# Row norms of a masked attention product: the sum over partition groups by a matmul with a fold matrix, or by sixteen small copies

## The chip, the core and the metric

The kernel runs on one core of a Trainium2 chip. The metric is the device time of one execution in microseconds. Five engines work side by side: TensorE (PE) multiplies matrices, VectorE (DVE), ScalarE (ACT) and GpSimd (POOL) work elementwise, SyncE (SP) issues the transfers. They order their work by semaphores. Times below are in us from the start of the profiled span, if nothing else is said.

## What is computed

For each of 8 batches, with x of 1024 x 256 and a 0/1 matrix adj of 1024 x 1024:

```python
q = jnp.einsum('bnd,ed->bne', x, Wq)
k = jnp.einsum('bnd,ed->bne', x, Wk)
v = jnp.einsum('bnd,ed->bne', x, Wv)
rel = adj.T[None, :, :] * jnp.einsum('bnd,bmd->bnm', q, k)
rel = rel / jnp.linalg.norm(rel, axis=2, keepdims=True)
out = layernorm(x + jnp.einsum('bnm,bmd->bnd', rel, v), axis=-1)
```

Each row n of rel is divided by its norm over m. The change concerns how these norms are summed up.

## The kernel before

The work goes in 16 units: unit u is one half (512 rows n) of one batch. q and k are folded into one product y = x (Wq^T Wk) for each unit, scores are y times x, and rel is kept transposed: a tile has 128 values of m on the partitions and the unit's 512 rows n as columns, so a unit has 8 tiles. The division by the norm is put off to the end of the unit, where rel has become zt (rel times x) and then the output (zt times Wv). For accuracy every operand is split into a high and a low part (`_hi`, `_lo`), and every product is three matmuls.

In a unit each of the 8 tiles goes through the same steps. TensorE computes the scores into one of four PSUM banks (`ring`); VectorE multiplies them by adj (`mask`, L720); ScalarE writes the high part `rel_hi` and then the square of the tile (L477, L534); VectorE subtracts for the low part `rel_lo` (`rel_split`, L703); GpSimd adds the squares of the 8 tiles up (`sqsum`, `add_square`, L647). TensorE then multiplies rel and x into the two banks `zt` (`rel_x`), of which ScalarE and VectorE make `zt_hi` and `zt_lo`, and after that come the projections by Wv into `fin` (`finish`).

A unit's sums of squares are finished in the following unit, among that unit's own steps: in unit u, p = u - 1 is the unit that is finished. `sqsum` holds 128 partitions by 512 columns, and the sum of a column over all partitions is wanted, placed on the partition where row n lies in the output. VectorE does it in steps. `column_sums` (L741) transposes blocks of 32 x 32 and sums over 32 partitions: the result `colsum` has 16 columns, and the four groups of 32 partitions each hold a part of the sums of other rows. `column_hi` and `column_lo` (L748, L703) split it into `colsum_hl`. TensorE multiplies that by `fold`, a 0/1 matrix that is 1 wherever two partitions differ by a multiple of 32 (`norms`, L377), into a corner of `fin[1]`. `keep_own` (L758) copies from it, under the 0/1 mask `own_quad`, the entries that belong to the own partition group, and `norm_squares` (L764) adds four parts and two halves up to `normsq`, 4 values a partition. GpSimd raises that to the power -1/2 (`inverse_norm`, L634), and VectorE multiplies the projections by it and adds x (`add_x`, L776). `shift` (L797) belongs to the layer norm of the unit before that. GpSimd builds `fold` and `own_quad` ahead of the first unit, ScalarE copies `fold`.

Every engine executes its own list in the order in which the code stands; nothing is reordered. VectorE's list in a unit starts: mask 0, column_sums, rel_split 0, column_hi, mask 1, column_lo, rel_split 1, zt_split 0, mask 2, zt_split 1, rel_split 2, y_split 0, mask 3, wait for the norm matmul, shift, keep_own, rel_split 3, norm_squares, two add_x, mask 4. On TensorE `norms` stands between `scores` 3 and `rel_x` 0 (in unit 15 behind `rel_x` 0). `rel_x` 0 waits for both `zt_lo` of the unit before, as does the first projection. GpSimd's list differs between odd and even units: the splits of the next inputs (`xt_lo`, `xn_lo`) stand between the additions of squares at other places. Units 2 to 13 are the body of a loop of four units; the last unit's norms and projections stand behind it, as a tail.

Of the kernel before, what the change touches and what calls it, by code (L numbers as in the profile page):

```python
# [6 lines left out]
F32R = mybir.dt.float32r  # L7
# [6 lines left out]
P = 128  # L14
# [26 lines left out]
def at(u, n):  # L41
    return isinstance(u, int) and u == n
# [40 lines left out]
def build(nc, x, xT, adj, wqk, wvT, out):  # L83
    ctx = ExitStack()
    with ctx:
        def sb(name, shape, dt=F32):
            return ctx.enter_context(nc.sbuf_tensor(name, shape, dt))
# [4 lines left out]
        def sem(name):  # L92
            return ctx.enter_context(nc.semaphore(name))
# [18 lines left out]
        wv_hl = sb("wv_hl", [P, KT, 2, D], F32R)  # L112
        g_hi = sb("g_hi", [P, KT, D], F32R)
        g_lo = sb("g_lo", [P, KT, D], F32R)
        fold_raw = sqsum[0][:, 0:P]
        fold = sb("fold", [P, P], F32R)
        colsum = sb("colsum", [P, COLS])
        colsum_hl = sb("colsum_hl", [P, 2, COLS], F32R)
        own_quad = sb("own_quad", [P, 2 * COLS])
        own_sum = sb("own_sum", [P, 2 * COLS])  # L120
        minus_half = sb("minus_half", [P, NT])
        normsq = sb("normsq", [P, NT])
        rnorm = [sb(f"rnorm{h}", [P, NT]) for h in range(2)]
# [21 lines left out]
        wv_hi_done = sem("wv_hi_done")  # L145
        wv_lo_done = sem("wv_lo_done")
        minus_half_done = sem("minus_half_done")
        fold_steps = sem("fold_steps")
        fold_done = sem("fold_done")
        quad_steps = sem("quad_steps")  # L150
        zeros_done = sem("zeros_done")

        xt_hi_done = sem("xt_hi_done")
# [17 lines left out]
        fin_full = sem("fin_full")  # L171

        colsum_done = sem("colsum_done")
        colsum_hi_done = sem("colsum_hi_done")
        colsum_lo_done = sem("colsum_lo_done")
        norm_full = sem("norm_full")
        own_kept = sem("own_kept")
        normsq_done = sem("normsq_done")
        rnorm_done = sem("rnorm_done")

# [32 lines left out]
                return ring[n][:, 0:D]  # L213
            return fin[n // 2][:, (n % 2) * D:(n % 2 + 1) * D]

        norm_out = fin[1][:, 0:2 * COLS]

        block = ctx.enter_context(nc.Block())

# [72 lines left out]
        def _(pe):  # L292
            def mm(o, l, r, start, stop):
                return nc.tensor.matmul(o, l, r, start=start, stop=stop)  # L294
# [79 lines left out]
                if m in (1, 3, 5) and not at(w, LAST):  # L374
                    last.then_inc(xn_used, 1)

            def norms(w):  # L377
                if at(w, 0):
                    pe.wait_ge(fold_done, 1)
                else:  # L380
                    pe.wait_ge(x_added, w * NT)
                pe.wait_ge(colsum_lo_done, w + 1)
                mm(norm_out, fold[:, :], colsum_hl[:, :, :].rearrange("p h c -> p (h c)"),
                   True, True).then_inc(norm_full, 1)

            def finish(w, n):
                if n == 0:
                    pe.wait_ge(zt_lo_done, w * KT + KT)
                    if at(w, 0):
                        pe.wait_ge(wv_hi_done, 1)  # L390
                        pe.wait_ge(wv_lo_done, 1)
                if n % 2 == 0 and not at(w, 0):
                    pe.wait_ge(x_added, w * NT + (n + 2 - NT))
                if n == 2:
                    pe.wait_ge(own_kept, w + 1)
                for d in range(KT):
                    project(w, n, d)

# [9 lines left out]
            def unit(u, k):  # L408
                p, kp = u - 1, (k - 1) % BODY
                w, kw = u + 1, (k + 1) % BODY  # L410
                has_p, has_w = not at(u, 0), not (at(u, 0) or at(u, LAST))
                scores(u, k, 0)
                if has_p:
                    rel_x(p, kp, 6)
                scores(u, k, 1)
                if has_p:
                    rel_x(p, kp, 7)
                scores(u, k, 2)
                if has_w:
                    project_y(w, kw, 0)  # L420
                scores(u, k, 3)
                if has_p and not at(u, LAST):
                    norms(p)
                rel_x(u, k, 0)
                if at(u, LAST):
                    norms(p)
                if has_p:
                    finish(p, 0)
                    finish(p, 1)
                scores(u, k, 4)  # L430
                rel_x(u, k, 1)
                if has_p:
                    finish(p, 2)
                    finish(p, 3)
                scores(u, k, 5)
                rel_x(u, k, 2)
                if has_w:
                    project_y(w, kw, 1)
# [20 lines left out]
            rel_x(u, k, 7, (0,))  # L459
            for m in (4, 5, 6):  # L460
                rel_x(u, k, m, (1,))
            norms(u)
            rel_x(u, k, 7, (1,))
            pe.wait_ge(zt_lo_done, u * KT + 1)
            for n in range(3):
# [9 lines left out]
        def _(act):  # L475
            def to_hi(dst, src):
                return nc.scalar.activation(dst, src, ACT.Copy)  # L477
# [8 lines left out]
            to_hi(g_hi[:, :, :].rearrange("p k d -> p (k d)"), g_bank[:, :]).then_inc(g_hi_done, 1)  # L486
            for i in range(1, 4):
                split_xt0(i)
            act.wait_ge(fold_steps, 2 * QB)
            to_hi(fold[:, :], fold_raw).then_inc(fold_done, 1)  # L490

            def split_xt(u, k, i):

# [116 lines left out]
        @block.gpsimd  # L610
        def _(pool):
            nc.gpsimd.memset(minus_half[:, :], -0.5).then_inc(minus_half_done, 1)
            nc.gpsimd.memset(fold_raw, 0.0).then_inc(fold_steps, 1)
            nc.gpsimd.memset(own_quad[:, :], 1.0).then_inc(quad_steps, 1)

            for i, q in enumerate(range(1 - QB, QB)):
                pool.wait_ge(fold_steps, i + 1)
                nc.gpsimd.affine_select(out=fold_raw, in_=fold_raw, compare_op=ALU.not_equal,
                                        fill=1.0, base=q * QUAD, pattern=[[-1, P]],
                                        channel_multiplier=1).then_inc(fold_steps, 1)  # L620

            cols = [[0, 2 * NT], [-QUAD, QB]]
            pool.wait_ge(quad_steps, 1)
            nc.gpsimd.affine_select(out=own_quad[:, :], in_=own_quad[:, :], compare_op=ALU.is_ge,
                                    fill=0.0, base=0, pattern=cols, channel_multiplier=1).then_inc(quad_steps, 1)
            pool.wait_ge(quad_steps, 2)
            nc.gpsimd.affine_select(out=own_quad[:, :], in_=own_quad[:, :], compare_op=ALU.is_ge,
                                    fill=0.0, base=QUAD - 1, pattern=[[0, 2 * NT], [QUAD, QB]],
                                    channel_multiplier=-1).then_inc(quad_steps, 1)
            pool.wait_ge(minus_half_done, 1)  # L630

            def inverse_norm(w, kw):
# [68 lines left out]
        def _(dve):  # L701
# [4 lines left out]
            nc.vector.memset(own_sum[:, :], 0.0).then_inc(zeros_done, 1)  # L706
            for i in range(4):
                if i == 1:
                    dve.wait_ge(g_hi_done, 1)
# [34 lines left out]
            def column_hi(w):  # L744
                dve.wait_ge(colsum_done, w + 1)
                if not at(w, 0):
                    dve.wait_ge(norm_full, w)
                nc.vector.tensor_copy(colsum_hl[:, 0, :], colsum[:, :]).then_inc(colsum_hi_done, 1)  # L748

            def column_lo(w):  # L750
                dve.wait_ge(colsum_hi_done, w + 1)
                to_lo(colsum_hl[:, 1, :], colsum[:, :], colsum_hl[:, 0, :]).then_inc(colsum_lo_done, 1)

            def wait_norm(w):
                dve.wait_ge(norm_full, w + 1)

            def keep_own(w):
                nc.vector.copy_predicated(own_sum[:, :], own_quad[:, :].bitcast(U32), norm_out).then_inc(own_kept, 1)  # L758

            def norm_squares(w):  # L760
                dve.wait_ge(own_kept, w + 1)
                if not at(w, 0):
                    dve.wait_ge(rnorm_done, w)
                nc.vector.tensor_reduce(normsq[:, :],  # L764
                                        own_sum[:, :].rearrange("p (h t a) -> p t h a", h=2, t=NT),
                                        AX.XY, ALU.add).then_inc(normsq_done, 1)

            def add_x(w, kw, n):
                h = kw % 2
# [43 lines left out]
            def unit(u, k):  # L813
# [4 lines left out]
                if has_p:  # L818
                    column_sums(p, kp)
                rel_split(u, k, 0)  # L820
                if has_p:
                    column_hi(p)
                mask(u, k, 1)
                if has_p:
                    column_lo(p)
                rel_split(u, k, 1)
                if has_p:
                    zt_split(p, 0)
# [4 lines left out]
                if has_w:  # L833
                    y_split(w, kw, 0)
                mask(u, k, 3)
                if has_p:
                    wait_norm(p)
                if has_q:
                    shift_of(u - 2, k)
                if has_p:  # L840
                    keep_own(p)
                rel_split(u, k, 3)
                if has_p:
                    norm_squares(p)
# [40 lines left out]
            for w in range(2):  # L885
                for e in range(KT):
                    y_split(w, w, e)
            dve.wait_ge(zeros_done, 2)
            dve.wait_ge(quad_steps, 3)
            run_units(dve, unit)  # L890

            w, kw = LAST, LAST % BODY
            column_sums(w, kw)
            column_hi(w)
            column_lo(w)
            zt_split(w, 0)
            wait_norm(w)
            keep_own(w)
            norm_squares(w)
            zt_split(w, 1)  # L900
            for n in (0, 2):
# [38 lines left out]
```

## Time and profile before

| | |
|---|---|
| time, median of 3 runs | 464.82 us (463.78 to 465.66) |
| the profiled execution | 464.72 us, of which the span is 463.0 |
| TensorE (PE), busy | 449.6 us, 97% of the span, 2156 matmuls |
| VectorE (DVE) | 291.0 us, 63% |
| ScalarE (ACT) | 237.2 us, 51% |
| GpSimd (POOL) | 255.1 us, 55% |
| mean granted TensorE clock | 0.994 of full speed |
| moved by DMA | 37.7 MB, 81 GB/s on the mean |

The page gives busy times, the profile's chain of waits gives the work that ended last, and the timelines of single engines give the start and the length of every instruction. A timeline row may overlap the next: an instruction's record goes from its start to the end of its result, and the next of the same engine can start before that. Idle time in brackets is counted from the end of the record before.

### The profile page before, as it was taken

What the parts mean: (1) busy time and instruction counts of PE and PEld (TensorE: products, weight loads), DVE (VectorE), ACT (ScalarE), POOL (GpSimd) and SP (SyncE); (2) the same over time, 40 slices, a digit from 0 to 9 for tenths busy, and PEclk for the clock granted to TensorE, in tenths of its full rate; (3) what the DMA queues carried; (4) which work ended last, traced back from release to release, by engine and by line L of the source; (5) the groups of instructions that cost most, each with busy time, mean ns of one, the idle gap of its engine ahead of it and who ended that gap; (6) DMA issues with size and microseconds to landing.
All of it is one profiled execution on the core that took longest, in us unless ns stands there. A gap on an engine that the chain in (4) does not pass through costs nothing.

```text
span 463.0 us, 7234 instructions
## 1 busy us (share of the span) xinstructions
PE 449.6 (97%) x2156; PEld 377.7 (82%) x2156; DVE 291.0 (63%) x635; ACT 237.2 (51%) x450; POOL 255.1 (55%) x221
## 2 busy tenths in 40 slices
PE   8998999999999999999999999999999999999983
PEld 7877888888888888888888888888888888888762
DVE  3456656676666666657657565667666666665664
ACT  4555346464554655555464554645455465554451
POOL 2384646735666555755647464673566655563442
PEclk9999999999999999999999999999999999999997
DMA  7901002303032021311213120220303203020211
GB/s 276 407 21 45 31 17 92 103 35 136 0 138 93 30 106 45 136 45 59 77 45 136 45 105 31 91 99 37 136 0 136 91 19 119 1 91 1 78 59 46
DMA packets 10819, 37.72 MB, mean 81 GB/s; under 512 B 1200, under 2 KB 1712, under 8 KB 10800
## 3 DMA queue, kind: packets, MB, share of 16 engines
q1 hardware_dynamic: 10800, 37.49, 21.9%
q8 instruction: 9, 0.15, 0.1%
q14 instruction: 10, 0.08, 0.1%
HBM read 29.10 MB, written 8.39 MB: 81 GB/s over the span
## 4 chain that ended last, share of the span: by engine, by line
PE 86%; DVE 5%; ACT 4%; issue 2%; POOL 1%; POOLq 0%; DVEq 0%
PE ring L294 43%; PE zt L294 34%; PE fin L294 9%; DVE ring L720 2%; ACT rel_hi L477 2%; ACT sq L534 1%; DVE rel_lo L703 1%; POOL sqsum L647 1%; DVE xo L776 1%; DVE zt_lo L703 1%; DVE stats L781 0%; POOL rstd L639 0%; ACT zt_hi L477 0%; DVE wv_hl L703 0%; ACT sqsum L534 0%
## 5 line engine op out<-in xcount | busy, mean ns | idle before, releaser
L647 POOL TENSOR_TENSOR sqsum<-sqsum,sq 128x512 f32<-128x512 f32 x112 | 145.0, 1295 | 152.7 <-ACT sq L534 152.7
L477 ACT ACTIVATE rel_hi<-ring 128x512 fp32r<-128x512 f32 x128 | 76.6, 599 | 205.6 <-DVE ring L720 205.6
L703 DVE TENSOR_TENSOR rel_lo<-ring,rel_hi 128x512 fp32r<-128x512 f32 x128 | 88.6, 692 | 121.2 <-ACT sq L534 115.7
L294 PE MATMUL zt<-rel_hi,xn_hi 128*128 128x512 f32 x256 | 101.4, 396 | 3.8 <-DVE zt_lo L703 2.3
L294 PE MATMUL ring<-y_hi,xt_hi 128*128 128x512 f32 x256 | 100.0, 391 | 0.0
L294 PE MATMUL ring<-y_lo,xt_hi 128*128 128x512 f32 x256 | 100.0, 390 | 0.0
L294 PE MATMUL zt<-rel_hi,xn_lo 128*128 128x512 f32 x256 | 99.8, 390 | 0.0
L294 PE MATMUL zt<-rel_lo,xn_hi 128*128 128x512 f32 x256 | 99.8, 390 | 0.0
L294 PE MATMUL ring<-y_hi,xt_lo 128*128 128x512 f32 x256 | 99.6, 389 | 0.0
L720 DVE TENSOR_TENSOR ring<-ring,adj_sb 128x512 f32<-128x512 f32 x128 | 88.1, 688 | 10.2 <-PE ring L294 9.7
L534 ACT ACTIVATE sq<-ring 128x512 f32<-128x512 f32 x112 | 66.6, 594 | 0.0
L294 PEld LDWEIGHTS zt<-rel_hi,xn_hi 128*128 128x128 f32 x256 | 48.1, 188 | 15.7 <-issue 2.9
L294 PEld LDWEIGHTS ring<-y_hi,xt_lo 128*128 128x128 f32 x256 | 48.1, 188 | 10.2
L294 PEld LDWEIGHTS zt<-rel_hi,xn_lo 128*128 128x128 f32 x256 | 48.0, 188 | 10.1
L294 PEld LDWEIGHTS zt<-rel_lo,xn_hi 128*128 128x128 f32 x256 | 48.1, 188 | 9.3
L294 PEld LDWEIGHTS ring<-y_hi,xt_hi 128*128 128x128 f32 x256 | 48.2, 188 | 9.1
L294 PEld LDWEIGHTS ring<-y_lo,xt_hi 128*128 128x128 f32 x256 | 48.2, 188 | 8.8
L294 PE MATMUL fin<-wv_hl,zt_hi 128*128 128x256 f32 x240 | 44.2, 282 | 0.0
L294 PEld LDWEIGHTS fin<-wv_hl,zt_hi 128*128 128x128 f32 x240 | 39.1, 190 | 2.5
L776 DVE SCALAR_TENSOR_TENSOR xo<-fin,rnorm,xo 128x256 f32<-128x256 f32 x60 | 27.0, 470 | 18.8 <-POOL rnorm L634 11.6
L662 POOL TENSOR_TENSOR xn_lo<-raw,xn_hi 128x512 fp32r<-128x512 f32 x28 | 36.3, 1295 | 0.0
L654 POOL TENSOR_TENSOR xt_lo<-raw,xt_hi 128x512 fp32r<-128x512 f32 x28 | 36.3, 1295 | 0.0
(61 smaller groups left out, 482.7 us busy)
## 6 DMA issues: line engine op xcount, KB each, us to landing
raw<-xT SPq DMA_DIRECT2D x16, 512.0 KB, 3.3
xo<-x SPq DMA_DIRECT2D x16, 512.0 KB, 3.2
out<-xo SPq DMA_DIRECT2D x15, 512.0 KB, 2.7
raw<-x SPq DMA_DIRECT2D x14, 512.0 KB, 3.2
adj_sb<-adj SPq DMA_DIRECT2D x8, 512.0 KB, 10.3
wqk_sb<-wqk SPq DMA_DIRECT2D x1, 512.0 KB, 3.5
out<-xo SPq DMA_DIRECT2D x4, 128.0 KB, 2.3
wv_raw<-wvT SPq DMA_DIRECT2D x1, 256.0 KB, 10.0
```

The source lines that it names most:

```text
L294: return nc.tensor.matmul(o, l, r, start=start, stop=stop)
L477: return nc.scalar.activation(dst, src, ACT.Copy)
L534: nc.scalar.activation(dst[:, :], ring[s_bank(u, k, j)][:, :], ACT.Square).then_inc(squared, 1)
L647: nc.gpsimd.tensor_tensor(sqsum[h][:, :], sqsum[h][:, :], sq[(ADDS * h + j - 1) % 2][:, :], ALU.add).then_inc(added, 1)
L654: nc.gpsimd.tensor_tensor(xt_piece(xt_lo[nb], i), raw_xt(i), xt_piece(xt_hi[nb], i).bitcast(F32), ALU.subtract).then_inc(xt_lo_done, 1)
L662: nc.gpsimd.tensor_tensor(xn_piece(xn_lo, i), raw_xn(u, i), xn_piece(xn_hi, i).bitcast(F32), ALU.subtract).then_inc(xn_lo_done, 1)
L703: return nc.vector.tensor_tensor(dst, src, hi.bitcast(F32), ALU.subtract)
L720: nc.vector.tensor_tensor(t, t, adj_sb[:, j, (k % 2) * HALF:(k % 2 + 1) * HALF], ALU.mult).then_inc(masked, 1)
L776: nc.vector.scalar_tensor_tensor(t, fin_of(w, n), rnorm[h][:, n:n + 1], t, ALU.mult, ALU.add).then_inc(x_added, 1)
```

## The change

The norm matmul, the fold matrix with its high part, the split of `colsum`, the mask `own_quad` and the predicated copy go, and with them their semaphores and the steps of GpSimd, ScalarE and VectorE ahead of the first unit that set them up. `colsum` is now moved by VectorE itself: `move_quads(w, a)` has four copies, one for each source group q of 32 partitions, each of 32 partitions by 4 elements, to partition group a of a new tile `quads`, at the place q of the last dimension. Four calls make sixteen copies a unit. `norm_squares` sums `quads` over its last dimension.

```diff
+        quads = sb("quads", [P, NT, QB])
...
-            def norms(w):
-                if at(w, 0):
-                    pe.wait_ge(fold_done, 1)
-                else:
-                    pe.wait_ge(x_added, w * NT)
-                pe.wait_ge(colsum_lo_done, w + 1)
-                mm(norm_out, fold[:, :], colsum_hl[:, :, :].rearrange("p h c -> p (h c)"),
-                   True, True).then_inc(norm_full, 1)
...
-                if n == 2:
-                    pe.wait_ge(own_kept, w + 1)
...
-            act.wait_ge(fold_steps, 2 * QB)
-            to_hi(fold[:, :], fold_raw).then_inc(fold_done, 1)
...
-            def keep_own(w):
-                nc.vector.copy_predicated(own_sum[:, :], own_quad[:, :].bitcast(U32), norm_out).then_inc(own_kept, 1)
+            def move_quads(w, a):
+
+                for q in range(QB):
+                    if a == 0 and q == 0:
+                        dve.wait_ge(colsum_done, w + 1)
+                        if not at(w, 0):
+                            dve.wait_ge(normsq_done, w)
+                    nc.vector.tensor_copy(quads[a * QUAD:(a + 1) * QUAD, :, q],
+                                          colsum[q * QUAD:(q + 1) * QUAD, :].rearrange("p (t a) -> p a t", a=QB)[:, a, :]
+                                          ).then_inc(quad_kept, 1)
 
             def norm_squares(w):
-                dve.wait_ge(own_kept, w + 1)
+                dve.wait_ge(quad_kept, w * COLS + COLS)
...
+                nc.vector.tensor_reduce(normsq[:, :], quads[:, :, :], AX.X, ALU.add).then_inc(normsq_done, 1)
...
-                if has_p:
-                    column_hi(p)
                 mask(u, k, 1)
                 if has_p:
-                    column_lo(p)
+                    move_quads(p, 0)
+                    move_quads(p, 1)
                 rel_split(u, k, 1)
...
                 mask(u, k, 3)
-                if has_p:
-                    wait_norm(p)
                 if has_q:
                     shift_of(u - 2, k)
                 if has_p:
-                    keep_own(p)
+                    move_quads(p, 2)
+                    move_quads(p, 3)
                 rel_split(u, k, 3)
...
             column_sums(w, kw)
-            column_hi(w)
-            column_lo(w)
+            for a in range(QB):
+                move_quads(w, a)
             zt_split(w, 0)
-            wait_norm(w)
-            keep_own(w)
             norm_squares(w)
             zt_split(w, 1)
```

Three places show how the lists of the engines change. A row is a line of the code, the operation, what it writes and reads (buffer numbers left out) and its shape. The first is VectorE in a unit of the loop, from the column sums to the second zt_lo; before:

```order
L741 TENSOR_REDUCE colsum<-sqsum 128x16
...
L703 TENSOR_TENSOR rel_lo<-ring,rel_hi 128x512
L748 CAST colsum_hl<-colsum 128x16
...
L720 TENSOR_TENSOR ring<-ring,adj_sb 128x512
L703 TENSOR_TENSOR colsum_hl<-colsum,colsum_hl 128x16
...
L703 TENSOR_TENSOR rel_lo<-ring,rel_hi 128x512
...
L703 TENSOR_TENSOR zt_lo<-zt,zt_hi 128x512
```

and now:

```order
L694 TENSOR_REDUCE colsum<-sqsum 128x16
...
L657 TENSOR_TENSOR rel_lo<-ring,rel_hi 128x512
...
L673 TENSOR_TENSOR ring<-ring,adj_sb 128x512
L704 COPY quads<-colsum 32x4 x8
...
L657 TENSOR_TENSOR rel_lo<-ring,rel_hi 128x512
...
L657 TENSOR_TENSOR zt_lo<-zt,zt_hi 128x512
```

Eight copies stand between the mask of tile 1 and rel_split of tile 1, where the low part of `colsum` stood. The second place is VectorE in the same unit, from the mask of tile 3 to the square sums; before:

```order
L720 TENSOR_TENSOR ring<-ring,adj_sb 128x512
L797 SCALAR_TENSOR_TENSOR shift<-meanvar,rstd 128x4
L758 COPY_PREDICATED own_sum<-own_quad,fin 128x32
...
L703 TENSOR_TENSOR rel_lo<-ring,rel_hi 128x512
L764 TENSOR_REDUCE normsq<-own_sum 128x4
```

and now:

```order
L673 TENSOR_TENSOR ring<-ring,adj_sb 128x512
L743 SCALAR_TENSOR_TENSOR shift<-meanvar,rstd 128x4
L704 COPY quads<-colsum 32x4 x8
...
L657 TENSOR_TENSOR rel_lo<-ring,rel_hi 128x512
...
L712 TENSOR_REDUCE normsq<-quads 128x4
```

The other eight copies stand behind `shift`, where the predicated copy stood. The third place is VectorE in the tail, now:

```order
L657 TENSOR_TENSOR rel_lo<-ring,rel_hi 128x512
L694 TENSOR_REDUCE colsum<-sqsum 128x16
L704 COPY quads<-colsum 32x4 x16
L657 TENSOR_TENSOR zt_lo<-zt,zt_hi 128x512
L712 TENSOR_REDUCE normsq<-quads 128x4
L657 TENSOR_TENSOR zt_lo<-zt,zt_hi 128x512
```

All sixteen copies stand there ahead of the first zt_lo, where the two small steps of `colsum_hl` stood, and the predicated copy between the first zt_lo and the square sums is gone.

## Rows read from the trace of the kernel before

**Rows 1.** The page: busy time of each engine.

```profile
PE 449.6 (97%) x2156; PEld 377.7 (82%) x2156; DVE 291.0 (63%) x635; ACT 237.2 (51%) x450; POOL 255.1 (55%) x221
```

**Rows 2.** Chain that ended last, by time: start, length, engine, tile, line, matmuls.

```profile
210.31 1.49 PE zt L294 x6
211.81 1.42 PE fin L294 x12
...
214.61 1.36 PE zt L294 x6
...
265.38 1.49 PE zt L294 x6
```

**Rows 3.** Timeline of TensorE, even unit: start, length, line, operation, tiles, shapes.

```profile
237.67 0.18 PE L294 MATMUL fin<-colsum_hl,fold 128*128 128x32 f32 x1
```

**Rows 4.** Timeline of VectorE, the same even unit and the next column sums.

```profile
230.70 0.71 DVE L741 TRANSPOSE_TENSOR_REDUCE colsum<-sqsum 128x16 f32<-128x512 f32 x1 [0.29 <-POOL sqsum L647]
...
232.43 0.70 DVE L720 TENSOR_TENSOR ring<-ring,adj_sb 128x512 f32<-128x512 f32 x1
...
234.84 0.69 DVE L703 TENSOR_TENSOR rel_lo<-ring,rel_hi 128x512 fp32r<-128x512 f32 x1 [1.64 <-ACT sq L534]
...
236.64 0.68 DVE L703 TENSOR_TENSOR zt_lo<-zt,zt_hi 128x512 fp32r<-128x512 f32 x1
...
239.76 0.15 DVE L797 SCALAR_TENSOR_TENSOR shift<-meanvar,rstd 128x4 f32<-128x4 f32 x1
239.83 0.19 DVE L758 COPY_PREDICATED own_sum<-own_quad,fin 128x32 f32<-128x32 uint32 x1
241.07 0.69 DVE L703 TENSOR_TENSOR rel_lo<-ring,rel_hi 128x512 fp32r<-128x512 f32 x1 [1.05 <-ACT sq L534]
...
258.16 0.71 DVE L741 TRANSPOSE_TENSOR_REDUCE colsum<-sqsum 128x16 f32<-128x512 f32 x1 [0.21 <-POOL sqsum L647]
```

**Rows 5.** Timeline of TensorE, last unit and tail.

```profile
430.20 0.47 PE L294 MATMUL zt<-rel_hi,xn_hi 128*128 128x512 f32 x1 [1.00 <-DVE zt_lo L703]
430.51 0.39 PE L294 MATMUL zt<-rel_lo,xn_hi 128*128 128x512 f32 x1
...
453.22 0.50 PE L294 MATMUL ring<-wv_hl,zt_hi 128*128 128x256 f32 x2 [0.35 <-DVE zt_lo L703]
```

**Rows 6.** Timeline of VectorE, last unit and tail.

```profile
429.38 0.68 DVE L703 TENSOR_TENSOR zt_lo<-zt,zt_hi 128x512 fp32r<-128x512 f32 x1
...
433.21 0.69 DVE L703 TENSOR_TENSOR rel_lo<-ring,rel_hi 128x512 fp32r<-128x512 f32 x1 [1.05 <-ACT sq L534]
...
449.25 0.18 DVE L748 CAST colsum_hl<-colsum 128x16 fp32r<-128x16 f32 x1
449.46 0.18 DVE L703 TENSOR_TENSOR colsum_hl<-colsum,colsum_hl 128x16 fp32r<-128x16 f32 x1
```

**Rows 7.** Timeline of ScalarE ahead of the first unit.

```profile
10.48 0.60 ACT L477 ACTIVATE y_hi<-ring 128x512 fp32r<-128x512 f32 x1 [0.39 <-PE ring L294]
```

**Rows 8.** Instructions of the tiles colsum and shift: duration in ns, min/median/max, first and last start.

```profile
L748 DVE CAST colsum_hl<-colsum x16: 164/165/176, 39.8 to 449.3; 128x16 fp32r<-128x16 f32 x16
...
L797 DVE SCALAR_TENSOR_TENSOR shift<-meanvar,rstd x15: 150/154/812, 74.6 to 447.0; 128x4 f32<-128x4 f32 x15
```

**Rows 9.** Timeline of VectorE, the odd unit ahead of that even one.

```profile
204.90 0.70 DVE L720 TENSOR_TENSOR ring<-ring,adj_sb 128x512 f32<-128x512 f32 x1
205.50 0.17 DVE L703 TENSOR_TENSOR colsum_hl<-colsum,colsum_hl 128x16 fp32r<-128x16 f32 x1
...
212.23 0.81 DVE L797 SCALAR_TENSOR_TENSOR shift<-meanvar,rstd 128x4 f32<-128x4 f32 x1
...
213.54 0.69 DVE L703 TENSOR_TENSOR rel_lo<-ring,rel_hi 128x512 fp32r<-128x512 f32 x1 [0.40 <-ACT sq L534]
```

**Rows 10.** Timeline of GpSimd, the same odd unit.

```profile
211.73 1.30 POOL L654 TENSOR_TENSOR xt_lo<-raw,xt_hi 128x512 fp32r<-128x512 f32 x1
...
229.37 1.29 POOL L647 TENSOR_TENSOR sqsum<-sqsum,sq 128x512 f32<-128x512 f32 x1
```

More of the change, by code:

```diff
@@ L114, in build @@
         g_lo = sb("g_lo", [P, KT, D], F32R)
-        fold_raw = sqsum[0][:, 0:P]
-        fold = sb("fold", [P, P], F32R)
         colsum = sb("colsum", [P, COLS])
-        colsum_hl = sb("colsum_hl", [P, 2, COLS], F32R)
-        own_quad = sb("own_quad", [P, 2 * COLS])
-        own_sum = sb("own_sum", [P, 2 * COLS])
+        quads = sb("quads", [P, NT, QB])
         minus_half = sb("minus_half", [P, NT])
@@ L147, in build @@
         minus_half_done = sem("minus_half_done")
-        fold_steps = sem("fold_steps")
-        fold_done = sem("fold_done")
-        quad_steps = sem("quad_steps")
         zeros_done = sem("zeros_done")
@@ L173, in build @@
         colsum_done = sem("colsum_done")
[L174 to L177, printed above, removed]
+        quad_kept = sem("quad_kept")
         normsq_done = sem("normsq_done")
@@ L214, in fin_of @@
             return fin[n // 2][:, (n % 2) * D:(n % 2 + 1) * D]
-        norm_out = fin[1][:, 0:2 * COLS]
         block = ctx.enter_context(nc.Block())
@@ L421, in unit @@
                 scores(u, k, 3)
-                if has_p and not at(u, LAST):
-                    norms(p)
                 rel_x(u, k, 0)
-                if at(u, LAST):
-                    norms(p)
                 if has_p:
@@ L461, in _ @@
                 rel_x(u, k, m, (1,))
-            norms(u)
             rel_x(u, k, 7, (1,))
@@ L612, in _ @@
             nc.gpsimd.memset(minus_half[:, :], -0.5).then_inc(minus_half_done, 1)
[L613 to L629, printed above, removed]
             pool.wait_ge(minus_half_done, 1)
@@ L705, in _ @@
             nc.vector.memset(sq[0][:, :], 0.0).then_inc(zeros_done, 1)
-            nc.vector.memset(own_sum[:, :], 0.0).then_inc(zeros_done, 1)
             for i in range(4):
@@ L742, in column_sums @@
                                         AX.X, ALU.add, apply_transpose=True).then_inc(colsum_done, 1)
[L744 to L755, printed above, removed]
-            def keep_own(w):
-                nc.vector.copy_predicated(own_sum[:, :], own_quad[:, :].bitcast(U32), norm_out).then_inc(own_kept, 1)
+            def move_quads(w, a):
[7 more added lines that the diff above has]
+                                          ).then_inc(quad_kept, 1)
             def norm_squares(w):
-                dve.wait_ge(own_kept, w + 1)
+                dve.wait_ge(quad_kept, w * COLS + COLS)
                 if not at(w, 0):
                     dve.wait_ge(rnorm_done, w)
-                nc.vector.tensor_reduce(normsq[:, :],
-                                        own_sum[:, :].rearrange("p (h t a) -> p t h a", h=2, t=NT),
-                                        AX.XY, ALU.add).then_inc(normsq_done, 1)
+                nc.vector.tensor_reduce(normsq[:, :], quads[:, :, :], AX.X, ALU.add).then_inc(normsq_done, 1)
             def add_x(w, kw, n):
@@ L887, in _ @@
                     y_split(w, w, e)
-            dve.wait_ge(zeros_done, 2)
-            dve.wait_ge(quad_steps, 3)
             run_units(dve, unit)
```

## The prediction

> **What bounds the kernel now.** I read the page first, then the chain of waits in order of time, then the timelines of single engines over two neighbouring units. TensorE is busy 97% of the span while VectorE has 291.0 us of work in 463.0 [rows 1]. The chain says the same: in mid-program it is one unbroken row of matmul groups [rows 2]. Two neighbouring units, an odd and an even one, take 265.38 - 210.31 = 55.07 us [rows 2]. So a matmul that goes saves its own time, and VectorE work costs nothing, as long as VectorE delivers in time. The reader should look for the narrowest delivery. TensorE issues the norm matmul of the even unit at 237.67, and the first product of the unit (rel_x for m = 0) right behind it [rows 3]. That product needs both zt_lo, and the second is written from 236.64 to 237.32 [rows 4]. After such a wait TensorE takes another 0.14 us to start (zt_lo ends at 429.38 + 0.68 = 430.06, the matmul starts at 430.20) [rows 5, 6]. So 0.21 us of margin is left there, and everything in this forecast is about that margin and about the tail.
>
> **What goes on TensorE.** The six matmuls behind a norm matmul take 1.49 us in the chain, six without one take 1.36 [rows 2]: 0.13 us a unit. It occurs in units 1 to 14 in front of rel_x, where TensorE is the bound: 14 x 0.13 = 1.82 us off. In unit 15 it stands behind the product that waited 1.00 us for zt_lo [rows 5], and VectorE sets the pace from there on: nothing. In the tail 0.13 more could go, if VectorE lets it (below).
>
> **What goes elsewhere.** The fold matrix and the masks are built by GpSimd and ScalarE before the first unit. ScalarE's next instruction after the fold still waits 0.39 us for TensorE [rows 7]. That is hidden now and saves nothing; nothing becomes exposed when it goes.
>
> **What VectorE gets: sixteen copies of 32 partitions by 4 elements a unit**, eight behind the second mask and eight behind the fourth. The trace has no such copy. Two bounds: a small instruction that overlaps its neighbour starts 0.07 us after it (239.76 to 239.83) [rows 4]; one that waits for its neighbour by semaphore starts 0.21 us after it (449.25 to 449.46) [rows 6]. Rounded outward, d is between 0.07 and 0.22 us. Every overlapping pair in the trace starts at partition 0 on both sides, and here the input starts at another group of 32 partitions each time, so I don't count on the overlap. I take d = 0.17, the middle of the duration of the existing small copy (164 to 176 ns) [rows 8], without a semaphore's gap.
>
> Rows first: 0.07 us between two small instructions. The Trainium skill, "VectorE: DVE Perf Modes", section "Two Vector instructions with no wait between them", says that an instruction whose input or output starts in another quadrant than the last one's is held until all earlier ones have finished. No row here has a changed quadrant, so the trace neither agrees nor disagrees. By the overlapping row the sum below comes to 462.8, by that rule it would be the sum that I take.
>
> *First eight.* They follow the mask of tile 1, and VectorE then waits 1.64 us for ScalarE anyway [rows 4]. 8 x 0.17 = 1.36 us fits, and would up to d = 0.2. Cost 0.
>
> *Second eight, even unit.* They follow shift (239.76 to 239.91) and end at 239.91 + 1.36 = 241.27; rel_split(3) started at 241.07 [rows 4]. It is 0.20 us late, and with it the square sums, the rnorm on GpSimd and all masks behind. I call this e = 0.20.
>
> *Second eight, odd unit.* Here shift takes 0.81 us, until 213.04 [rows 9]: that is the end of GpSimd's xt_lo, 211.73 + 1.30 [rows 10]. Six of the fifteen shifts do so (the short ones' median is 154 ns, the longest 812 [rows 8]), in units 3 to 13. The copies come behind: 213.04 + 1.36 = 214.40 where rel_split(3) started at 213.54 [rows 9]. So D = 8d - 0.50 = 0.86 us late. Queued behind it on VectorE is the rest of the unit, one step behind the other through ScalarE and GpSimd, up to GpSimd's last addition (229.37) [rows 10] and the next unit's column sums (230.70) [rows 4].
>
> *What covers D in the next, even unit.* Two VectorE steps of 0.60 us each (204.90 to 205.50 is one) [rows 9] lead from column sums to the mask of tile 1: it could have started at 230.70 + 1.20 = 231.90, but waited for its tile until 232.43 [rows 4]. From that mask to the end of zt_lo it is 237.32 - 232.43 = 4.89 us. With the delay zt_lo ends at 231.90 + 0.86 + 4.89 = 237.65, TensorE starts 0.14 later, and a restart costs 0.08 more (430.20 to 430.51 is 0.31 us, a matmul in a row takes 1.36/6 = 0.23) [rows 2, 5]: 237.87. Without the odd unit's norm its slot is 237.67 - 0.13 = 237.54. TensorE stalls 0.33 us, six times, in units 4 to 14. A pair thus changes by -0.26 + 0.33 = +0.07.
>
> *Last unit.* It has the short shift, and rel_split(3) at 433.21 has the same 1.05 us of idle time ahead as in the even unit [rows 4, 6]. VectorE sets its end: e = 0.20 late.
>
> *Tail.* All sixteen stand between the column sums and zt_split(0): 449.25 + 16 x 0.17 = 451.97 [rows 6]. zt_lo is there 0.69 later, 452.66; TensorE starts at 452.80, loses 0.08, and has nine projection matmuls of 1.42/12 us [rows 2], 1.07 in all, to do: 453.95. Those that need the other half started at 453.22 [rows 5]. 0.73 us lost, and the 0.13 that the norm matmul would give is gone too.
>
> **Sum** against the profiled execution (464.72 us, span 463.0): two units outside the pairs -0.26, six pairs 6 x 0.07 = +0.42, last unit +0.20, tail +0.73, in all +1.09: 465.8. The median before is 0.10 above the profiled execution, so on its scale 465.9, +0.2%.
>
> **Rivals.**
> 1. *The copies overlap* (d = 0.07). For it: all independent small instructions seen do. Against it: none of those changes its partitions. Then D = 0.06, nothing stalls, the tail's copies end at 450.4 and the tail keeps its 0.13: -1.82 - 0.13 = -1.95, 462.8 (462.9 on the median's scale).
> 2. *VectorE's own loop becomes the bound: slower.* From mask of tile 1 (odd, 204.90) to column sums (230.70) are 25.80 us, from that of the even unit (232.43) to 258.16 another 25.73, and 1.20 twice between [rows 4, 9]: 53.93 us, none of it waiting for TensorE. With the copies it is 53.93 + D + e. TensorE's pair is 54.81 plus its stall D - 0.53; the loop passes it from e = 0.35, which is d = 0.19. At d = 0.22 (D = 1.26, e = 0.60) a pair takes 55.79, +0.72; six are 4.3, less 0.26, plus 0.60 and 1.53 in the tail: +6.2, 470.9 (471.0). For it: the two serial small instructions at 0.21. Against it: part of those 0.21 is a semaphore's gap, which the copies don't have between them.
> 3. *The delay never reaches TensorE*: some slack I put at the end of a step lies inside it, and the 0.33 is covered. Then -1.82 + 0.20 + 0.73 = -0.9: 463.8 (463.9). For it: margins of 0.2 us are read from rounded rows. Against it: the rows repeat from pair to pair (210.31, 265.38) within 0.02.
>
> A side rule: the Trainium skill, "SBUF — State Buffer", section "SBUF: two separate sides", says that a VectorE instruction in a two-port mode can't run beside a GpSimd one, which fits the 0.81 us of shift. If it holds for these copies, they would also wait in unit 1, and a seventh stall would add 0.33 us; I leave that in the range.
>
> **Chances.** Forecast (d from 0.15 to 0.19: 464.4 to 467.3) 0.52; overlap 0.16; the loop 0.24; covered delay 0.08. A measurement of this kernel can tell about 0.5%, 2.3 us. The overlap ends just short of that and passes it only with a little more than 0.13 us a unit: faster 0.07. Slower takes the loop and the forecast's upper end (above d = 0.185): 0.34. Same: 0.59. The range goes from the overlap's 462.7 to 470.5 (d = 0.215); beyond lie about 0.06 below and 0.08 above.
>
> **What would show it.** The start-to-start distance of the copies in VectorE's timeline (0.17; 0.07 for rival 1, over 0.19 for rival 2). zt groups of 1.36 us in place of 1.49, and a TensorE wait for zt_lo of about 0.3 us in units 4, 6 to 14 and in no odd unit; in rival 2 VectorE waits for TensorE nowhere in the pair. rel_split(3) 0.2 us late in even units and 0.9 in odd ones. In the tail zt_split(0) at the end of sixteen copies, and TensorE waiting for it. The forecast is wrong if copies wait for GpSimd one by one, if shift no longer waits for xt_lo, or if the tail hides its copies.

## The result and the profile after

| | before | after |
|---|---|---|
| time, median of 4 runs | 464.56 us (463.78 to 465.66) | 473.47 us (473.10 to 474.92) |
| ratio, 95% interval | | 1.0197 [1.0177, 1.0218] |
| the profiled execution | 464.72 us, span 463.0 | 474.92 us, span 473.0 |

The change costs 8.9 us. The forecast was 465.9, and the range ended at 470.5: the prediction was wrong, and the time lies 3.0 us above its range.

The page after, which answers to [rows 1] (busy time), gives VectorE 33.2 us more and TensorE 2 us more, with 16 matmuls fewer. Its queue part (packets, MB, share) has a line that the prediction did not look at:

```profile
span 473.0 us, 7344 instructions
...
PE 451.6 (95%) x2140; PEld 377.2 (80%) x2140; DVE 324.2 (69%) x842; ACT 237.2 (50%) x449; POOL 252.1 (53%) x210
...
q14 instruction: 20, 0.16, 0.1%
```

That queue carried 20 packets; the page before says 10 there (`q14 instruction: 10`). By the name that the profile gives it, the engines' own code arrives on it, 8 KB a packet (0.16 MB by 20). The ten more all fall between 165 and 390 us, over the second and third round of the loop, where the kernel before has none on this queue.

Where the time went is seen in the chain of waits (start, length, engine, tile). Row by row this is the first product, rel_x for m = 0, of units 4, 6, 8, 10 and 12:

```profile
127.60 1.62 PE zt L283 x6
...
185.14 1.63 PE zt L283 x6
...
242.28 1.61 PE zt L283 x6
...
299.76 2.90 PE zt L283 x6
...
356.69 1.61 PE zt L283 x6
```

Before, a pair of units took 55.07 us [rows 2]. Now the pairs take 57.54, 57.14, 57.48 and 56.93 us: about 2 us more in the four pairs of the loop, while the prediction had added 0.07 to each. And one group of six matmuls, 1.36 us elsewhere, takes 2.90.

VectorE's timeline in the even unit 6, the first unit after a jump back of the loop (start, length, line, operation, in brackets the idle time ahead):

```profile
174.41 0.69 DVE L657 TENSOR_TENSOR rel_lo<-ring,rel_hi 128x512 fp32r<-128x512 f32 x1 [1.22 <-ACT sq L505]
177.48 0.70 DVE L673 TENSOR_TENSOR ring<-ring,adj_sb 128x512 f32<-128x512 f32 x1 [2.38 <-PE ring L283]
...
180.61 1.50 DVE L704 COPY quads<-colsum 32x4 f32<-32x4 f32 x8
182.41 0.69 DVE L657 TENSOR_TENSOR rel_lo<-ring,rel_hi 128x512 fp32r<-128x512 f32 x1 [0.31 <-ACT sq L505]
...
184.22 0.68 DVE L657 TENSOR_TENSOR zt_lo<-zt,zt_hi 128x512 fp32r<-128x512 f32 x1
...
217.14 1.53 DVE L704 COPY quads<-colsum 32x4 f32<-32x4 f32 x8
218.71 0.69 DVE L657 TENSOR_TENSOR rel_lo<-ring,rel_hi 128x512 fp32r<-128x512 f32 x1
...
244.55 1.54 DVE L704 COPY quads<-colsum 32x4 f32<-32x4 f32 x8
246.12 0.69 DVE L657 TENSOR_TENSOR rel_lo<-ring,rel_hi 128x512 fp32r<-128x512 f32 x1
```

The first eight copies lie where [rows 4] had 1.64 us of idle time, and 0.31 of it is left. The second eight are seen in an odd unit (217.14) and in an even one (244.55): from the first copy to rel_split(3) it is 1.57 us each time, 0.196 a copy. But the row to look at is the mask at 177.48. It starts 2.38 us after VectorE's last work had ended, and the same happens at the next jump (292.10, 2.33 idle). In this pause and just behind it two packets come in on the instruction queue, at 175.5 and 178.0 (DMA view of 174 to 179 us; the same view of the kernel before has no line of that queue):

```profile
q14 instruction: 2, 0.02, 1.1%
```

The bracket at the mask names TensorE, wrongly: TensorE's timeline shows the tile's last matmul long done, and then TensorE itself waiting:

```profile
174.12 0.39 PE L283 MATMUL ring<-y_hi,xt_lo 128*128 128x512 f32 x1
...
182.28 0.39 PE L283 MATMUL ring<-y_hi,xt_lo 128*128 128x512 f32 x1
185.14 0.47 PE L283 MATMUL zt<-rel_hi,xn_hi 128*128 128x512 f32 x1 [2.47 <-POOL xn_lo L616]
...
242.28 0.47 PE L283 MATMUL zt<-rel_hi,xn_hi 128*128 128x512 f32 x1 [0.53 <-POOL xn_lo L616]
...
299.76 0.76 PE L283 MATMUL zt<-rel_hi,xn_hi 128*128 128x512 f32 x1 [2.43 <-POOL xn_lo L616]
```

TensorE stands still in units 4, 6, 8, 10 and 12, as forecast, but for 2.47 and 2.43 us in the units behind a jump. The bracket names GpSimd's xn_lo. By the code this product asks only for a piece of xn_lo that was finished in the unit before; the last thing it asks for is the second zt_lo, written until 184.90. (It starts 0.24 us behind that, and 0.35 in unit 8, where [rows 5, 6] had 0.14; why, stays open.)

The last view is that of the windows, cut around the first long stall (window, length, busy time and instructions of PE, PEld, DVE, ACT, POOL, granted TensorE clock, DMA share, GB/s):

```profile
177.50:185.00 7.50, 5.16 (x23) 3.94 (x21) 6.25 (x16) 4.84 (x10) 2.49 (x2) 1.00 0.00 1
185.00:187.00 2.00, 1.86 (x9) 1.63 (x10) 1.47 (x3) 0.92 (x2) 1.29 (x1) 0.91 0.36 111
187.00:191.00 4.00, 4.00 (x18) 3.63 (x18) 2.58 (x12) 3.04 (x6) 1.06 (x2) 0.62 0.19 76
191.00:195.00 4.00, 4.00 (x25) 3.52 (x24) 2.95 (x7) 1.60 (x3) 3.56 (x3) 1.00 0.42 147
...
299.00:301.00 2.00, 1.24 (x3) 1.08 (x4) 1.37 (x3) 1.53 (x3) 1.38 (x2) 0.57 0.23 45
301.00:305.00 4.00, 4.00 (x21) 3.44 (x21) 3.20 (x13) 2.92 (x6) 0.94 (x2) 0.79 0.28 109
```

Behind both long stalls of this execution the granted clock falls: it is 0.50, the lower of the levels 2.4 and 1.2 GHz, from 186.65 to 190.06 and from 299.29 to 302.70 (the 0.62 and 0.57 of the windows are mixtures), and in 4 us TensorE does 18 matmuls instead of 25. That is what stretched the group of 2.90 us.

### The profile page after: what moved, and what is told of

Same layout as the page of the kernel before. It is cut to its first block, busy times and chain, and to the rows that moved or that the text cites. A ratio compares the mean times of both kernels' runs of the same rounds, so it can differ in the third digit from the quotient of the medians.

```text
span 473.0 us, 7344 instructions
## 1 busy us (share of the span) xinstructions
PE 451.6 (95%) x2140; PEld 377.2 (80%) x2140; DVE 324.2 (69%) x842; ACT 237.2 (50%) x449; POOL 252.1 (53%) x210
## 4 chain that ended last, share of the span: by engine, by line
PE 64%; DVE 12%; issue 11%; ACT 8%; POOL 4%; DMA 1%; DVEq 0%; ACTq 0%; POOLq 0%
PE ring L283 30%; PE zt L283 25%; PE fin L283 8%; DVE ring L673 6%; ACT sq L505 4%; ACT rel_hi L450 2%; DVE rel_lo L657 2%; POOL xn_lo L616 1%; POOL sqsum L601 1%; ACT zt_hi L450 1%; DVE stats L727 1%; DVE zt_lo L657 1%; DMA wqk_sb<-wqk 1%; DVE xo L722 1%; ACT sqsum L505 1%
## 5 line engine op out<-in xcount | busy, mean ns | idle before, releaser
L704 DVE COPY quads<-colsum 32x4 f32<-32x4 f32 x256 | 42.0, 164 | 7.5
L283 PE MATMUL fin<-wv_hl,zt_hi 128*128 128x256 f32 x240 | 45.4, 287 | 0.0
L283 PEld LDWEIGHTS fin<-wv_hl,zt_hi 128*128 128x128 f32 x240 | 40.4, 196 | 2.5
L588 POOL TENSOR_TENSOR rnorm<-normsq,minus_half 128x4 f32<-128x4 f32 x16 | 16.3, 1018 | 45.8 <-DVE normsq L712 45.8
```

The lines of the kernel that those rows point to most:

```text
L588: nc.gpsimd.tensor_tensor(rnorm[kw % 2][:, :], normsq[:, :], minus_half[:, :], ALU.pow).then_inc(rnorm_done, 1)
L704: nc.vector.tensor_copy(quads[a * QUAD:(a + 1) * QUAD, :, q], colsum[q * QUAD:(q + 1) * QUAD, :].rearrange("p (t a) -> p a t", a=QB)[:, a, ...
```

## The experiments

The counts below leave these out: 257 before and 313 now. Its rival: the copies alone do it, because VectorE can't have a unit's list done in time, and the 2.4 us are a wait for another engine. All ratios are against the kernel before, measured beside each experiment; its median there is 464.21 to 464.35 us.

**1. The changed kernel without VectorE's loop.** TensorE, ScalarE, GpSimd and SyncE keep theirs.

```diff
-            run_units(dve, unit)
+            for u in range(UNITS):
+                unit(u, u % BODY)
```

> The changed kernel with VectorE's list written out for all 16 units instead of a loop of four units run three times; every instruction and its order stay. Theory A (code loading): in the changed kernel VectorE starts the first mask of units 6 and 10, the first behind the loop's jump back, 2.4 us late while instruction packets arrive on the instruction queue, and that costs about 8 us; without the jump this goes, and what is left is the cost of the copies themselves: 465 to 466.5 us, no TensorE wait of 2.5 us at units 6 and 10, waits of 0.2 to 0.6 us in units 4 to 14. Theory B (the copies and GpSimd's xn_lo, which the profile names as the releaser): nothing changes, 473 us.

Measured: 467.97 us, 1.0074 [1.0054, 1.0093]. No mask waits 2.4 us any more, and 13 packets come in on the instruction queue. So 5.5 us hang on the loop's jump, and 3.8 on the copies (the kernel before was at 464.21 beside this run and at 464.56 beside the changed kernel, so the two add up to 9.3 and not to 8.9). The chain of this kernel, the same products:

```profile
128.19 1.61 PE zt L283 x6
...
183.52 1.62 PE zt L283 x6
...
239.11 1.63 PE zt L283 x6
...
294.38 1.63 PE zt L283 x6
...
349.94 1.60 PE zt L283 x6
```

The pairs take 55.33, 55.59, 55.27 and 55.56 us. Against them the changed kernel's pairs are longer by 2.21, 1.55, 2.21 and 1.37: the first and third hold the late start, and into the second and fourth falls the slower clock behind it.

**2. The same edit on the kernel before.**

```diff
-            run_units(dve, unit)
+            for u in range(UNITS):
+                unit(u, u % BODY)
```

> The kernel before with VectorE's list written out for all 16 units. It is the control for the run above. Theory A: the kernel before has no late start behind the jump (its masks wait 0.67 us for TensorE there as elsewhere), so 464 to 465 us, unchanged. If writing the list out costs or gives something by itself, it shows here.

Measured: 464.23 us, 1.0001 [0.9991, 1.0012]. Taking the loop away gains nothing where its jump costs nothing, so experiment 1 measured the jump and no other good of straight code.

**3. All copies in one quadrant**, a group of 32 partitions. Number, shape, place and the loop stay; only the partitions don't change from copy to copy. This kernel leaves out the sums of the other partition groups, so its norms are not those of the reference.

```diff
-        quads = sb("quads", [P, NT, QB])
+        quads = sb("quads", [P, QB, NT, QB])
...
-                    nc.vector.tensor_copy(quads[a * QUAD:(a + 1) * QUAD, :, q],
-                                          colsum[q * QUAD:(q + 1) * QUAD, :].rearrange("p (t a) -> p a t", a=QB)[:, a, :]
+                    nc.vector.tensor_copy(quads[0:QUAD, a, :, q],
+                                          colsum[0:QUAD, :].rearrange("p (t a) -> p a t", a=QB)[:, a, :]
...
-                nc.vector.tensor_reduce(normsq[:, :], quads[:, :, :], AX.X, ALU.add).then_inc(normsq_done, 1)
+                nc.vector.tensor_reduce(normsq[:, :], quads[:, 0, :, :], AX.X, ALU.add).then_inc(normsq_done, 1)
```

> The changed kernel with all sixteen copies going from partitions 0 to 31 to partitions 0 to 31 (other places of a longer tile), so that the norms are not those of the reference; the number, the shape and the place of the copies stay, and the loop too. If the copies are slow because they change their partition group, their distance falls from 0.19 us to about 0.07 and rel_split(3) is no longer delayed. Theory A (the 8 us are code loading at the jump back): the late start at units 6 and 10 stays and with it most of the loss: 468 to 471 us. Theory B (the loss is the copies' duration): 462.5 to 463.5 us.

Measured: 465.78 us, 1.0037 [1.0023, 1.0051]. VectorE's timeline, the odd unit and the mask behind the jump:

```profile
175.76 0.70 DVE L675 TENSOR_TENSOR ring<-ring,adj_sb 128x512 f32<-128x512 f32 x1 [2.35 <-issue]
...
213.00 0.81 DVE L745 SCALAR_TENSOR_TENSOR shift<-meanvar,rstd 128x4 f32<-128x4 f32 x1
213.74 0.65 DVE L706 COPY quads<-colsum 32x4 f32<-32x4 f32 x8
214.32 0.69 DVE L658 TENSOR_TENSOR rel_lo<-ring,rel_hi 128x512 fp32r<-128x512 f32 x1
```

Eight copies now take 0.58 us to rel_split(3), 0.07 each, where the same eight took 1.57. The duration of a single record is nearly the same (median 152 ns, against 163), so it is the overlap that goes when partitions change. The late mask is still there, and here the bracket says "issue": the engine waited for nothing that the profile shows.

**4. The kernel before with a long list.** Fourteen one-element memsets a unit behind column_lo, where VectorE is idle, bring its body to 313 too.

```diff
+        pad = sb("pad", [P, 16])
...
+                    for i in range(14):
+                        nc.vector.memset(pad[0:1, i:i + 1], 0.0)
```

> The kernel before with fourteen memsets of one element a unit behind column_lo, where VectorE waits 1.64 us anyway: the loop's body on VectorE grows from 257 to 313 instructions, as long as in the changed kernel, and has no copies. Theory A (code loading once the body is that long): VectorE starts about 2.4 us late at units 6 and 10, TensorE stalls there, 468 to 473 us. Theory B: unchanged, 464 to 465 us.

Measured: 467.32 us, 1.0060 [1.0041, 1.0079]. VectorE's timeline, unit 6:

```profile
176.82 0.70 DVE L721 TENSOR_TENSOR ring<-ring,adj_sb 128x512 f32<-128x512 f32 x1 [2.38 <-issue]
...
180.13 0.22 DVE L828 MEMSET pad<- 1x1 f32 x14
181.83 0.69 DVE L704 TENSOR_TENSOR rel_lo<-ring,rel_hi 128x512 fp32r<-128x512 f32 x1 [1.48 <-ACT sq L535]
```

The memsets themselves take 0.22 us of a pause, 1.48 of which are left. The mask is late by the same 2.38 us, with 21 packets on the queue. TensorE and the clock behind it (timeline; windows as above):

```profile
184.56 0.47 PE L295 MATMUL zt<-rel_hi,xn_hi 128*128 128x512 f32 x1 [1.32 <-POOL xn_lo L663]
...
296.29 0.47 PE L295 MATMUL zt<-rel_hi,xn_hi 128*128 128x512 f32 x1 [1.47 <-POOL xn_lo L663]
```

```profile
186.00:190.00 4.00, 4.00 (x25) 3.54 (x24) 1.79 (x6) 3.04 (x6) 1.37 (x3) 1.00 0.28 105
```

So the length of the list alone, with nothing of the change, costs 3.1 us. Half of the 2.38 is covered by waits that the kernel before has, and the clock stays at 1.00.

**5. One quadrant, and no loop on VectorE.** Experiments 3 and 1 together.

```diff
-            run_units(dve, unit)
+            for u in range(UNITS):
+                unit(u, u % BODY)
```

> The changed kernel with all copies from partitions 0 to 31 to partitions 0 to 31 (so that the norms are not those of the reference) and VectorE's list written out without a loop: neither slow copies nor a jump back. Theory A (two separate losses): what is left is the saved norm matmul, 14 x 0.13 us and 0.13 in the tail, 462.0 to 462.6 us. Theory B (copies cost something else too, by their number or by GpSimd): 464 us or more.

Measured: 462.91 us, 0.9973 [0.9962, 0.9985], 1.35 us less than before (464.26). With copies that overlap and no jump, what the matmul's removal gives is there. Against experiment 3 the jump is worth 2.9 us.

**6. The real copies at other places, without the loop.** In even units the second eight were late by 0.41, in odd ones by more. The idle times in experiment 1's timeline take nine behind the second mask, three behind the second zt_split and four behind shift.

```diff
+SPREAD = (9, 12)
...
-                    move_quads(p, 0)
-                    move_quads(p, 1)
+                    move_quads(p, 0, SPREAD[0])
...
+                    move_quads(p, SPREAD[0], SPREAD[1])
...
-                    move_quads(p, 2)
-                    move_quads(p, 3)
+                    move_quads(p, SPREAD[1], 16)
```

> The changed kernel, VectorE's list written out, with the sixteen copies at other places: nine behind the mask of tile 1, three behind the second zt_split, four behind shift, where each group fits into idle time that the trace shows (0.196 us a copy: 1.77 of 1.81 us, 0.59 of 0.63 us; behind shift 0.78, which in odd units is 0.3 us too long and within the 0.53 us that the next unit covers). The tail stays: sixteen copies, about 1.1 us late. Theory A (the loss without the loop is D in odd units, e in even ones, and the tail): 464.2 - 1.8 + 1.1 = 463.3 to 463.8 us, no TensorE wait at zt in units 4 to 14. Theory B (sixteen held copies are too much wherever they stand): about 468 us.

Measured: 463.66 us, 0.9986 [0.9975, 0.9997]. No product of units 4 to 14 waits for zt any more. 4.3 us of experiment 1's 467.97 came from where the copies stand, not from their number.

**7. Half the padding.**

```diff
-                    for i in range(14):
+                    for i in range(7):
```

> The kernel before with seven memsets of one element a unit: the loop's body on VectorE has 285 instructions, between the 257 of the kernel before and the 313 of the changed kernel. If any excess over about 257 makes the code load anew at the jump back, VectorE starts units 6 and 10 about 2.4 us late and the time is about 467 us; if the length that still stays loaded lies above 285, the time is 464 to 465 us.

Measured: 464.55 us, 1.0004 [0.9994, 1.0015]. Body 285, 11 packets, and the mask in question waits as before:

```profile
174.63 0.70 DVE L721 TENSOR_TENSOR ring<-ring,adj_sb 128x512 f32<-128x512 f32 x1 [0.66 <-PE ring L295]
```

This also shows that seven such instructions in VectorE's pause cost nothing, and in experiment 4 the fourteen left 1.48 us of the pause: what it measured is the jump.

**8. Half of the tail's copies on ScalarE**, on top of experiment 6: eight stay on VectorE, and ScalarE makes eight between its two zt_hi.

```diff
+            act.wait_ge(colsum_done, LAST + 1)
+            act.wait_ge(normsq_done, LAST)
+            for i in range(8, 16):
+                a, q = i // QB, i % QB
+                nc.scalar.activation(quads[a * QUAD:(a + 1) * QUAD, :, q],
+                                     colsum[q * QUAD:(q + 1) * QUAD, :].rearrange("p (t a) -> p a t", a=QB)[:, a, :],
+                                     ACT.Copy).then_inc(quad_kept, 1)
...
-            move_quads(w, 0, 16)
+            move_quads(w, 0, 8)
```

> The spread kernel with the tail's sixteen copies shared: eight on VectorE, eight on ScalarE between its two zt_hi, where it waits 2.1 us. VectorE's copies then end at 449.25 + 1.57 = 450.8 on the scale of the trace before, zt_lo at 451.5, when TensorE comes to need it. Theory A: the tail loses nothing, 462.2 to 462.8 us, about 0.4% faster than the kernel before. Theory B (ScalarE's copies are much slower than 0.2 us, or delay its second zt_hi): 463.3 us or more.

Measured: 462.64 us, 0.9966 [0.9953, 0.9979]: faster than both kernels. ScalarE's timeline, and TensorE's wait in the tail:

```profile
448.25 1.83 ACT L581 ACTIVATE quads<-colsum 32x4 f32<-32x4 f32 x8
450.22 0.60 ACT L451 ACTIVATE zt_hi<-zt 128x512 fp32r<-128x512 f32 x1
```

```profile
451.59 0.51 PE L284 MATMUL ring<-wv_hl,zt_hi 128*128 128x256 f32 x2 [0.22 <-DVE zt_lo L665]
```

**9 and 10. Ten and twelve memsets**, to find the edge.

```diff
-                    for i in range(14):
+                    for i in range(10):
```

> The kernel before with ten one-element memsets a unit: 297 instructions in the loop's body on VectorE, between 285 (no late start) and 313 (2.4 us late at units 6 and 10, 467.3 us). No theory says on which side it falls: 464 to 465 us with the first mask of unit 6 waiting for TensorE, or about 467 us with packets on the instruction queue behind the jump.

```diff
-                    for i in range(14):
+                    for i in range(12):
```

> The same with twelve memsets a unit, 305 instructions in the body. If the body of 297 starts late, this one does too (about 467 us); if it is a matter of the body's length alone, the two and the runs of 285 and 313 show one edge between them and no return.

Measured: 467.30 us, 1.0062 [1.0042, 1.0082], and 467.88 us, 1.0075 [1.0054, 1.0095]. The masks behind the jumps are late in both (unit 6: 2.45 and 2.59 us; unit 10: 2.33 and 2.36), with 21 packets. The edge lies between 285 and 297 instructions (341 and 353 with the semaphore instructions). Whether it moves with the place in memory at which the body begins was not tried.

**11. Experiment 8's kernel back in the loop**, body 313.

```diff
-            for u in range(UNITS):
-                unit(u, u % BODY)
+            run_units(dve, unit)
```

> The fastest version so far (copies spread over idle time, half of the tail's on ScalarE, 462.6 us) put back into the loop of four units run three times, with 313 instructions in its body as in the changed kernel. Theory A (code loading alone, with the copies' delay out of the way): as in the padded kernel before, TensorE stalls 1.2 to 1.6 us at units 6 and 10 with its clock granted in full behind, so 462.6 + 3.1 = 465.2 to 466.2 us. Theory B (the loop costs 5.5 us whatever else stands in it, as in the changed kernel): 468 us.

Measured: 466.08 us, 1.0036 [1.0023, 1.0048], 3.4 us more than experiment 8. The jump, on VectorE and on TensorE:

```profile
175.78 0.70 DVE L681 TENSOR_TENSOR ring<-ring,adj_sb 128x512 f32<-128x512 f32 x1 [2.36 <-issue]
```

```profile
183.44 0.47 PE L284 MATMUL zt<-rel_hi,xn_hi 128*128 128x512 f32 x1 [1.67 <-POOL xn_lo L624]
```

The theory of code loading stands: the late start comes and goes with the loop (1, 5, 11) and with the length of its body (4, 7, 9, 10), with or without copies, and each time that it comes 20 or 21 packets arrive, ten or eleven more than before. That VectorE waits for these packets is read from their time and number; what it does in the pause itself the trace doesn't show. Its rival holds for the 3.8 us that are left without the jump.

## Why the prediction was wrong

**The step that failed first is "What VectorE gets: sixteen copies".** It counted time on VectorE and not instructions, so the sum had no term for the jump, which took 5.5 us (experiment 1). VectorE's body grew by 56 instructions (52 with the semaphore instructions), and at the jumps ahead of units 6 and 10 it starts 2.4 us late. The Trainium skill, "Runtime: NRT & Kernel Launch", section "Instruction fetch mechanics", says that a taken branch whose target isn't in the window of two pages that the engine holds makes it fetch the target page before it goes on, and calls this a reason to unroll. The rows agree with it as far as they go (2.4 us late, one 8 KB packet ahead of the first mask and one just behind its start), and I did not weigh it.

**The jump cost more here than alone**: 3.1 us in experiment 4, 3.4 in 11, 5.5 in the changed kernel. In the kernel before, the first mask of unit 6 waited 0.66 us for TensorE in any case (experiment 7's row), so a late start of 2.38 reached TensorE as 1.32. In the changed kernel the delay of the odd units had used such margins up, and the pair grew by 2.21. That gives 4.4 us for the two late starts.

**What the clock adds is another matter.** In the profiled execution the second and fourth pair are 2.9 longer, and the granted clock fell there. But two stretches of that length at half the clock take 0.007 off the mean granted clock of the whole execution. The profiled one has 0.990 (474.92 us); the changed kernel's executions of 473.10 and 473.26 us have 0.997, which leaves no room for them. Experiment 1's of 467.35 has 0.997 too. At equal mean clock the jump thus costs 5.8 to 5.9 us, and the profiled execution, where the clock fell, is longer by another 1.7 to 1.8. So the clock is not what makes the price 5.5 in place of 3.1. The late starts seen explain 4.4; what the rest is stays open, as no trace of such an execution was kept. That the long stall brought the clock down is read from two places in one trace; no run changed the stall alone.

**The mis-sized term is d.** I took 0.17, "the middle of the duration of the existing small copy", and gave as reason against more that part of 0.21 is a semaphore's gap. It was 0.196 with no wait for a semaphore between them. The formulas hold with it: D = 8 x 0.196 - 0.50 = 1.07 and e = 8 x 0.196 - 1.16 = 0.41. rel_split(3) comes 2.43 us after shift's start in the odd unit of the changed kernel (216.28 to 218.71) and 1.75 in the even one (244.37 to 246.12), where both were 1.31 [rows 4, 9]: 1.12 and 0.44 late. A pair of VectorE's loop is 53.93 + 1.07 + 0.41 = 55.41, the forecast's own stall gives 54.81 + 0.54 = 55.35, and experiment 1 measured 55.44 in the mean of four. By the size of d the kernel without the jump thus stands where the forecast and rival 2, to which I gave 0.24 and the point d = 0.19, meet. Rival 2's sign isn't there: in experiment 1 the first mask of the odd units 5, 7, 9 and 13 still waits 0.34 to 0.43 us for TensorE. Its 471.0 at d = 0.22 was above what copies alone cost. By its terms 0.196 gives -0.26 + 6 x 0.34 + 0.41 + 1.15 = +3.3; measured, without the jump, +3.8 (+2.5 to +4.3).

**What held.** That copies with changed partitions don't overlap: experiment 3 shows it, 0.07 against 0.196. The Trainium skill's rule in "VectorE: DVE Perf Modes", section "Two Vector instructions with no wait between them", says that a changed quadrant holds an instruction back; both rows agree with it. The first eight were hidden. Shift still waited for xt_lo in odd units (0.82 us). zt groups without a wait take 1.36, none 1.49. The tail exposed its copies:

```profile
462.65 0.50 PE L283 MATMUL ring<-wv_hl,zt_hi 128*128 128x256 f32 x2 [1.45 <-DVE zt_lo L657]
```

That is 1.45 us where [rows 5] had 0.35. The side rule held too. In unit 1, where no shift stands ahead, the copies meet GpSimd's xt_lo (two timelines of the changed kernel):

```profile
46.71 2.00 DVE L704 COPY quads<-colsum 32x4 f32<-32x4 f32 x8
```

```profile
46.01 1.30 POOL L608 TENSOR_TENSOR xt_lo<-raw,xt_hi 128x512 fp32r<-128x512 f32 x1
```

The group takes 2.00 us instead of 1.53, and its first copy 0.62, until 47.33, when xt_lo had ended (47.31). These rows agree with the side rule, that of the Trainium skill, "SBUF — State Buffer", section "SBUF: two separate sides", by which such a VectorE instruction can't run beside a GpSimd one.

**The forecast's saving** was 1.82 us (1.95 with the tail, rival 1). Experiment 5 is rival 1 without the jump, and gained 1.35 (0.7 to 1.8): a little less.

## What to carry to other kernels

An edit that adds small instructions inside a loop has two prices: the time between their starts, and the length of the loop's body, which past some length (here between 285 and 297 instructions) is loaded again at the jump; count the body, and look at the instruction queue's packets in the profile before and after. Small copies that go from one partition group to another don't overlap, so cost them at about 0.2 us each, and put them only into idle time that is long enough for all that stand there. With that the change is worth having: spread over the pauses, half of the tail's on ScalarE and without VectorE's loop it takes 462.64 us, 0.34% below the kernel before.

## What the runs showed that I had not expected

- One jump back over a body of 297 to 313 instructions (353 to 369 with the semaphore instructions) held VectorE up for 2.3 to 2.6 us; over 257 and 285 (313 and 341) it cost nothing. The profile puts the time on "issue", or on an engine whose work had long been done.
- TensorE's granted clock stayed at 1.00 behind stalls of 1.3 to 1.7 us (experiments 4, 9 and 11) and fell to 0.50 behind stalls of 2.43 and 2.47 us in the profiled execution of the changed kernel, so that there a late VectorE was paid for a second time. Two other executions of the same kernel, with a mean granted clock of 0.997, had no two such falls and took almost as long.
- ScalarE makes such a copy of 32 partitions by 4 elements in 0.23 us (1.83 for eight), nearly as fast as VectorE across partition groups.
